# Routing of a mixture-of-experts layer: earlier normalisation, gate products by token, a halved choice, token numbers by ScalarE

**Profiler page.** How to read it: one execution, slowest core, us unless ns; L and a number is a source line. 1 busy time by engine, 2 the same in 40 slices (tenths; PEclk the granted TensorE clock), 3 DMA queues, 4 the chain that set the end, 5 groups by cost and what they waited for, 6 DMA issues and landing times.

```text
span 859.3 us, 18504 instructions
## 1 busy us (share of the span) xinstructions
PE 781.3 (91%) x6083; PEld 657.0 (76%) x6084; DVE 506.8 (59%) x1191; ACT 378.5 (44%) x788; POOL 345.8 (40%) x405
## 2 busy tenths in 40 slices
PE   5899967899999999999998788857789999999997
PEld 4476735889999999999887566644568888888886
DVE  3697873533333333333333899963567777777774
ACT  1365632043333333333320565544237666576663
POOL 2243430545555555555532988831222121221210
PEclk9999988999999999999999999987899999999999
DMA  6990029012222222222226466600440000100100
GB/s 188 380 342 1 2 68 330 20 32 33 35 35 35 35 36 36 37 37 37 37 26 160 98 152 178 108 1 6 99 105 14 20 23 15 26 20 18 24 13 19
DMA packets 78654, 61.88 MB, mean 72 GB/s; under 512 B 46432, under 2 KB 72624, under 8 KB 78480
## 3 DMA queue, kind: packets, MB, share of 16 engines
q1 hardware_dynamic: 65936, 44.69, 17.7%
q0 software_dynamic: 12576, 16.55, 11.0%
q10 hardware_dynamic: 96, 0.04, 0.0%
HBM read 43.40 MB, written 11.57 MB: 64 GB/s over the span
## 4 chain that ended last, share of the span: by engine, by line
PE 68%; DVE 11%; issue 9%; POOL 5%; DMA 4%; ACT 2%; DVEq 1%; SPq 0%; ACTq 0%; POOLq 0%
PE psS L1475 15%; PE psB L1491 14%; PE psP L1280 8%; PE psB L1616 7%; PE psS L1584 7%; DVE experts L936 2%; DMA hn<-d_h,row_i 2%; PE psA L1521 2%; PE psA L1629 2%; PE psS L1533 2%; PE psP L1546 2%; PE psA L1280 1%; PE psS L1354 1%; PE psA L1336 1%; PE psA L1366 1%
## 5 line engine op out<-in xcount | busy, mean ns | idle before, releaser
L1475 PE MATMUL psS<-hT,kblk 128*128 128x128 f32 x1248 | 145.9, 275 | 1.3 <-issue 0.9
L1475 PEld LDWEIGHTS psS<-hT,kblk 128*128 128x128 f32 x1248 | 142.5, 192 | 1.8 <-issue 1.1
L1491 PE MATMUL psB<-experts,hid 128*128 x624 | 141.2, 379 | 0.8 <-DVE y_sb L1101 0.8
L1491 PEld LDWEIGHTS psB<-experts,hid 128*128 128x128 f32 x624 | 115.6, 190 | 15.3 <-issue 1.2
L538 POOL DMA_INDIRECT d_x<-y_sb,carry x39 | 63.1, 1618 | 120.1 <-DVE y_sb L1105 120.1
L312 ACT COPY kblk<-experts 128x1024 f32 x39 | 40.8, 1046 | 125.6 <-PE psS L1475 121.1
L312 DVE COPY kblk<-experts 128x1024 f32 x39 | 27.2, 696 | 109.6 <-PE psS L1475 108.7
L783 ACT ACTIVATE b_all<-psS,experts 128x1024 f32<-128x1024 f32 x64 | 77.4, 1209 | 12.0 <-DVE experts L1221 11.5
L1219 DVE TENSOR_REDUCE experts<-psS 128x1 f32<-128x1024 f32 x64 | 77.6, 1213 | 3.8 <-PE psS L1584 2.2
L1280 PE MATMUL psP<-ident,b_all 128*128 128x128 f32 x512 | 67.8, 276 | 4.8 <-ACT b_all L783 3.9
L1584 PE MATMUL psS<-keys_r,q_r 128*128 128x512 f32 x256 | 69.7, 415 | 0.0
(11 more groups left out here) (227 smaller groups left out, 1413.3 us busy)
## 6 DMA issues: line engine op xcount, KB each, us to landing
experts<-L_ffn_w SPq DMA_DIRECT2D x16, 1024.0 KB, 12.4
experts<-fside_Bx16xSxS SPq DMA_DIRECT2D x16, 512.0 KB, 4.3
keys_r<-keys_r POOLq DMA_DIRECT2D x16, 256.0 KB, 4.4
d_h<-hid SPq DMA_DIRECT2D x8, 256.0 KB, 3.3
d_x<-X SPq DMA_DIRECT2D x8, 256.0 KB, 3.5
q_r<-q_lo_r POOLq DMA_DIRECT2D x32, 64.0 KB, 1.9
out<-X SPq DMA_DIRECT2D x16, 128.0 KB, 1.7
X<-x SPq DMA_DIRECT2D x1, 1536.0 KB, 10.2
```

Of the source, the lines that this page charges most:

```text
L1475: last = pe.matmul(psS[:, r % 2, f * P:(f + 1) * P], w1_now[:, c, f * P:(f + 1) * P], hT[:, r % 2, c, :], start=c == 0, stop=c == KC - 1)
L1491: last = pe.matmul(psB[:, 0:D], hid_T[:, r % 2, f, :], experts[:, bass.ds(e, 1), o:o + D].rearrange("p o n -> p (o n)"), start=f == 0, sto ...
```

**Old kernel.**

| | before |
|---|---|
| median of three runs | 859.44 us (858.41 to 864.35) |
| the profiled execution's own time | 861.0 us |
| its span | 859.3 us |
| busy, share of the span: PE / DVE / ACT / POOL | 91% / 59% / 44% / 40% |
| chain of waits that ended last, by engine: PE / DVE / issue / POOL / DMA | 68% / 11% / 9% / 5% / 4% |
| mean granted TensorE clock | 0.97 |

**Reference program.**

```python
x = x + _L0_xattn_ref(_layernorm(x), ctx, wq, wk, wv, wo, rel_bias)
x = x + _L0_ffn_ref(_layernorm(x), gate_w, w1, b1, w2, b2)
...
def _L0_ffn_ref(x, gate_w, w1, b1, w2, b2):          # TOPK = 2, E = 8, F = 1024
    x_flat = x.reshape(s * b, h)                     # 2048 tokens x 256
    logits = x_flat @ gate_w.T                       # 2048 x 8
    probs = jax.nn.softmax(logits / TEMPERATURE, axis=-1)
    topk_probs, topk_idx = jax.lax.top_k(probs, TOPK)
    hidden = jax.nn.relu(jnp.einsum('th,ehf->tef', x_flat, w1) + b1[None])
    all_out = jnp.einsum('tef,efh->teh', hidden, w2) + b2[None]
    gathered = jnp.take_along_axis(all_out, topk_idx[:, :, None], axis=1)
    return jnp.sum(gathered * topk_probs[:, :, None], axis=1)
```

**Patch.**

- Groups 0 to 3 are normalised within the last two tile steps of the cross attention, with the statistics of tiles 0 to 14 spread over its last six; tiles 14 and 15 get their reciprocal deviation in a third, smaller GpSimd instruction. TensorE transposes groups 0 and 1 and multiplies group 0 ahead of its last output product.
- Gate products are made by token: the transposed rows are the stationary operand and the eight gate columns the moving one, so that logits come out as tokens x experts. The copy of the logits by ScalarE and their transposition back by TensorE go.
- The choice of the two best experts runs in two halves of eight tiles, the first as soon as groups 0 to 3 have their logits. Fourteen filler products are issued after the last gate product.
- The multiplication of in_block by the token numbers moves from GpSimd (two instructions) to ScalarE (one per tile). at_offset is made in two halves, each with its own signal.

```diff
 # GpSimd
-                        if r == NT - 3:
-                            some_rstd(1, 0, 0, TB)
+                    if r == NT - 3:
+                        some_rstd(l, 0, 0, TB)
+                    if l == 0 and r == NT - 1:
+                        some_rstd(0, 1, TB, NT - 2)
...
-            some_rstd(0, 0, 0, EARLY)
-            some_rstd(0, 1, EARLY, NT)
-            pool.wait_ge(G["r_one_hot_set"], 1)
-            for k in range(TOPK):
-                last = pool.tensor_tensor(in_block[:, k * NT:(k + 1) * NT, :], in_block[:, k * NT:(k + 1) * NT, :],
-                                          token16[:, :].unsqueeze(2).to_broadcast([P, NT, NBLK]), ALU.mult)
-            last.then_inc(G["r_in_block_set"], 1)
+            some_rstd(0, 2, NT - 2, NT)
 # ScalarE
-            def r_logitT(g, r):
-                act.wait_ge(G["r_logitT_ps"], g + 1)
-                act.copy(logitT[:, r % 2, :], (psA, psB)[r % 2][0:E, 0:2 * P]).then_inc(G["r_logitT"], 1)
...
+            act.wait_ge(G["r_one_hot_set"], 1)
+            for t in range(NT):
+                slabs = in_block[:, :, :].rearrange("p (k t) n -> p k t n", k=TOPK)[:, :, t, :]
+                last = act.mul(slabs, slabs, token[:, t:t + 1])
+            last.then_inc(G["r_in_block_set"], 1)
 # VectorE, body of the cross attention
+                    if r >= NT - 2:
+                        dve.wait_ge(A["rstd"], 3 * l + 1)
+                        for g in range(r - NT + 2, 2 * (r - NT + 2) + 1):
+                            group_normed(l, g, g)
                     dve.wait_ge(s["o_ps"], base + t + 1)
                     dve.wait_ge(s["scaleT"], base + t + 1)
                     dve.tensor_tensor(oT, psB[:, 0:D].rearrange("p (c n) -> p c n", c=KC), row_scaleT, ALU.mult).then_inc(s["oT"], 1)
...
+                    if l == 0 and r in (NT - 4, NT - 3):
+                        tile_stats(l, 2 * r - TB * 2, 2 * r - TB * 2 + 2)
+                    if r == NT - 1:
+                        group_normed(l, 3, 3)
+                    if l == 0 and r == NT - 2:
+                        tile_stats(l, NT - 4, NT - 2)
+                        tile_moments(l, TB, NT - 2)
+                    if l == 0 and r == NT - 1:
+                        tile_stats(l, NT - 2, NT - 1)
 # VectorE, routing
-            all_normed(0)
-            dve.wait_ge(G["r_logit_ps"], NG)
-            link(dve.tensor_copy(logit[:, :, :], psP[:, 0:NT * E].rearrange("p (t e) -> p e t", e=E)))
+            tile_stats(0, NT - 1, NT)
+            tile_moments(0, NT - 2, NT)
+            dve.wait_ge(A["rstd"], 2)
+            for g in range(TB // 2, NG - 1):
+                group_normed(0, g, g)
+            dve.wait_ge(A["rstd"], 3)
+            group_normed(0, NG - 1, NG - 1)
...
+            def two_best(half):
+                ts = slice(half * TB, (half + 1) * TB)
+                number = iota[:, 0:E].unsqueeze(2).to_broadcast([P, E, TB])
+                dve.wait_ge(G["r_logit_ps"], (half + 1) * NG // 2)
+                link(dve.tensor_copy(logit[:, :, ts], (psP, psB)[half][:, 0:TB * E].rearrange("p (t e) -> p e t", e=E)))
+                left = logit
+                for k in range(TOPK):
+                    over_experts(small[:, k, ts], left[:, :, ts], ALU.max)
+                    link(dve.tensor_tensor(ra[:, :, ts], left[:, :, ts], wide(small[:, k, ts]), ALU.is_equal))
+                    link(dve.scalar_tensor_tensor(ra[:, :, ts], ra[:, :, ts], -float(E), number, ALU.mult, ALU.add))
+                    over_experts(small[:, 4, ts], ra[:, :, ts], ALU.min)
+                    link(dve.tensor_tensor(hot[:, k, :, ts], ra[:, :, ts], wide(small[:, 4, ts]), ALU.is_equal))
...
+                dve.tensor_tensor(hot16[:, :, ts], hot[:, 0, :, ts], hot[:, 1, :, ts], ALU.add).then_inc(G["r_hot16"], 1)
             dve.wait_ge(G["tables_set"], 1)
+            two_best(0)
+            two_best(1)
...
-            last = dve.tensor_tensor(at_offset, offset.unsqueeze(2).to_broadcast([P, TOPK * NT, P]),
-                              iota16[:, :].unsqueeze(1).to_broadcast([P, TOPK * NT, P]), ALU.is_equal)
-            last.then_inc(G["r_at_offset_set"], 1)
+            for k in range(TOPK):
+                n = slice(k * NT, (k + 1) * NT)
+                dve.tensor_tensor(at_offset[:, n, :], offset[:, n].unsqueeze(2).to_broadcast([P, NT, P]),
+                                  iota16[:, :].unsqueeze(1).to_broadcast([P, NT, P]), ALU.is_equal).then_inc(G["r_at_offset_set"], 1)
 # TensorE
+            def gate(g, r):
+                if r == 0:
+                    pe.wait_ge(G["gate_in"], 16)
+                pe.wait_ge(A["hT"], g + 1)
+                for i in range(2):
+                    o = (2 * r + i) % TB * E
+                    for c in range(KC):
+                        last = pe.matmul((psP, psB)[r // (NG // 2)][:, o:o + E], hT_g[r % 2][:, c, i * P:(i + 1) * P], gateT[:, c, :],
+                                         start=c == 0, stop=c == KC - 1)
+                last.then_inc(G["r_logit_ps"], 1)
...
-                    if l == 1 and r == NT - 1:
-                        g_hT(1, 0, 0)
+                    if r == NT - 1:
+                        g_hT(l, 0, 0)
+                        if l == 0:
+                            g_hT(0, 1, 1)
+                            gate(0, 0)
...
-            for g in range(NG):
-                r_body(g, g)
-            r_back(NG - 1, NG - 1)
-            pe.wait_ge(G["r_hot16"], 1)
+            for g in range(1, NG):
+                if g + 1 < NG:
+                    g_hT(0, g + 1, g + 1)
+                gate(g, g)
+            keep_awake(14)
+            pe.wait_ge(G["r_hot16"], 2)
...
             pe.wait_ge(G["r_in_block_set"], 1)
-            pe.wait_ge(G["r_at_offset_set"], 1)
             for n in range(TOPK * NT):
+                if n % NT == 0:
+                    pe.wait_ge(G["r_at_offset_set"], n // NT + 1)
                 pe.matmul(psS[:, 1, 0:NBLK], at_offset[:, n, :], in_block[:, n, :], start=n == 0, stop=n == TOPK * NT - 1)
```

More of the change, by code:

```diff
@@ L32 @@
 X_FIRST = 4
-EARLY = NT - 4
 NG = NT // 2
@@ L125, in build @@
         iota16 = sb("iota16", [P, P], F16)
-        token16 = sb("token16", [P, NT], F16)
+        token = sb("token", [P, NT])
         nblk = sb("nblk", [P, 3, E])
@@ L143, in build @@
                 (hT[:, :, :, :].rearrange("p a c n -> p (a c n)"), hn[:, :, :].rearrange("p a n -> p (a n)"))]
-        logitT = y_sb[0:E, :, :]
         gateT = sb("gateT", [P, KC, E])
@@ L261, in build @@
             y_added r_weight r_weightT_ps r_weightT weights_kept r_to_set
-            tables_set h_out0 h_out1 h_out2 h_out3 r_logitT_ps r_logitT r_logit_ps
+            tables_set h_out0 h_out1 h_out2 h_out3 r_logit_ps
             r_less r_exp r_hot16 r_rank_ps r_rows_ps r_rows_set r_expert_set r_in_block_set r_one_hot_set r_parts_set r_at_offset_set
@@ L434, in _ @@
             pool.iota(iota16[:, :], [[1, P]], base=0, channel_multiplier=0, allow_small_or_imprecise_dtypes=True)
-            pool.iota(token16[:, :], [[P, NT]], base=1, channel_multiplier=1, allow_small_or_imprecise_dtypes=True)
+            pool.iota(token[:, :], [[P, NT]], base=1, channel_multiplier=1, allow_small_or_imprecise_dtypes=True)
             pool.iota(spare_row[:, :], [[1, 1]], base=B * S + 1, channel_multiplier=1, allow_small_or_imprecise_dtypes=True)
@@ L500, in some_rstd @@
             def some_rstd(l, n, t0, t1):
-                pool.wait_ge(A["veps"], 2 * l + n + 1)
+                pool.wait_ge(A["veps"], 3 * l + n + 1)
                 pool.tensor_tensor(inv_std[:, t0:t1], var_eps[:, t0:t1], minus_half[:, :].to_broadcast([P, t1 - t0]), ALU.pow)\
@@ L669, in r_hT @@
                 act.copy(hT_g[r % 2], psS[:, r % 2, 0:2 * D].rearrange("p (c n) -> p c n", c=KC)).then_inc(A["hT"], 1)
-            def r_logitT(g, r):
-                act.wait_ge(G["r_logitT_ps"], g + 1)
-                act.copy(logitT[:, r % 2, :], (psA, psB)[r % 2][0:E, 0:2 * P]).then_inc(G["r_logitT"], 1)
[L675 to L678, removed]
             r_hT(0, 0)
-            steps(act, [0, (1, NG - 1), NG - 1], r_body)
+            steps(act, [(1, NG - 1), NG - 1], r_hT)
             act.wait_ge(G["r_less"], 1)
@@ L888, in tile_moments @@
                 dve.tensor_scalar(var_eps[:, t0:t1], moments2[:, t0:t1, 1], EPS, None, ALU.add).then_inc(A["veps"], 1)
[L890 to L899, removed]
             def group_normed(l, g, r):
@@ L965, in body @@
                     dve.tensor_tensor(oT, psB[:, 0:D].rearrange("p (c n) -> p c n", c=KC), row_scaleT, ALU.mult).then_inc(s["oT"], 1)
[L966 to L969, removed]
+                    if r in (NT - 6, NT - 5):
                         i = (r - (NT - 6)) * TB // 2
                         tile_stats(l, i, i + TB // 2)
-                    if l == 1 and r == NT - 4:
+                    if r == NT - 4:
                         tile_moments(l, 0, TB)
[L974 to L977, removed]
```

(19 more changed lines are left out.)

**Outcome.** Run time went down by 1.2%.

The changed kernel takes 849.57 us (843.98 to 852.39, four runs) where the kernel before takes 860.1 us beside it: a ratio of 0.9875, 95% interval [0.984, 0.9909]. Timed a second time the same kernel gave 847.79 us against 858.95 us, 0.9863 [0.9836, 0.9891]. The ratios are the recorded ones, from fast runs alone, and can differ a little from the quotient of two medians.

What follows compares the result with a forecast made beforehand. Between first cross attention and first gathered block, a serial routing chain, not TensorE throughput, was taken as the bound. Savings of 9.6, 1.4 and 0.9 us, less 1, gave about 10.9 us: 848.5 us, range 845 to 855.

Steps and rivals of the forecast that it cites:

- start of the loop in the drain, shorter loop: Gate loop after the first cross attention: group 0 ahead of the last output product, the rest ending near 132.7; 9.6 us saved.
- half of the choice: Choice of the two best experts: only its second half follows the loop, about 3.4 us for 4.8; 1.4 us saved.
- earlier token products: Token products leave GpSimd's 6.53 us, but weights ready only at 159.43 and equally long TensorE filler let just 0.9 count.
- VectorE's extra work in the drain: Cross attention's drain: extra VectorE work, for which 1 us is taken off the saving.
- the other side: Eight-column products let TensorE's clock fall; loop and fillers at half rate lose 9.6 us and more, near 861 us; chance 0.05.

**Why the prediction was right, and which of its terms were not.**

It forecast 848.5 us, 10.9 less than before, from the start of the gate loop (transposes of normalised rows and gate products) within the cross attention's drain, a shorter loop, half a choice of experts and an earlier end of the token products. Measured were 849.57 us against 860.1, 10.5 less, and 847.79 against 858.95, 11.2 less, in a second timing. The way to the gain was the one forecast. That the number came so near is in part luck, as the terms show:

| term, us saved | forecast | in the traces |
|---|---|---|
| start of the loop in the drain, shorter loop | 9.6 | 11.41 |
| half of the choice | 1.4 | 0.33 |
| earlier token products | 0.9 | 1.43 |
| VectorE's extra work in the drain | -1.0 | -0.78 |
| up to the first block | 10.9 | 12.4 |

The traces are one execution each, and parts of a run that the change does not touch differ by up to 6 us between them (405.1 to 411.1 us from the last block to the end in the eight traces).

**The main cause is the earlier start of the gate loop.** With the normalisation alone put back behind the cross attention the kernel took 860.38 us against 858.91 us of the kernel before (ratio 1.0016): nothing was left of the gain. With the old form of the gate product alone put back it took 847.23 us (0.9851): no loss shows in the median. With both put back it took 855.59 us (0.9966). By the medians the earlier start is worth 8.4 us with the old form and 11 to 13 us with products by token, which do badly when the loop starts late. The rest of the change (choice in two halves, fillers, token products on ScalarE) is what is left when both are put back, some 3 us or 0.3%; the halved choice was not put back alone.

**Why the start is worth more than the wait it removes.** The kernel before let TensorE stand for 4.3 us, and its loop then began at a granted clock of 0.50, which held for 4.1 us; with both parts put back it held for some 4.6 us of the loop. Started in the drain, the loop has the full clock from its first transposes, and two groups' transposes and one gate product are done ahead of the last output product, which starts 1.0 to 1.1 us later for it. In the traces the stretch from the cross attention's last small sum to the first block shrinks from 50.47 to 42.46 us with the old form, and from 53.90 to 39.12 with products by token.

**The loop's term was mis-sized, 9.6 us forecast and 11.41 measured, by two errors that work against each other.** The prediction priced a group by token at about 1.75 us, with 0.15 us an instruction of the products; at full clock a group took 1.28 us and an instruction 0.10. Its sum had no fall of the clock, which stood only among the ways to the other side; the granted clock fell to half, and the products of the last two groups took 1.72 and 1.85 us instead of 0.96. Against 1.28 us a group the fall cost some 1.9 us at the loop's end, an estimate from these rows. What TensorE did before the fall was transposes and products of eight moving columns, without a gap: 6.30 us busy in a window of 6.30, weight loads as well. In all four traces with products by token and the early start the clock fell within the loop; in the one with the old form and the early start it stayed at 1.00. So the saving by token lasts as long as the clock holds. Where the loop started late at half clock, it did not get the full clock back in the one trace taken, took 2.45 us a group and was slower than the old form's 2.08.

The Trainium skill, "TensorE: Matmul & The Clock Gate", section "What's actually happening", says that half rate is the default and activity releases it. The old form's loop agrees (0.50, then 0.97 while busy); the loop by token does not, as it stayed at 0.50 for 20 us while TensorE was busy throughout, and here the measurement holds. The same page of the Trainium skill, section "LDWEIGHTS (loading the stationary operand)", says that a weight load goes by the columns loaded and not by the rows; the trace agrees in direction: a load of 128 columns took 0.19 us from 8 rows as from 128, and one of 8 columns 0.09 us. So a group by token keeps the weight loads as long busy as the products, 6.30 of 6.30 us, and the old form does not (2.25 of 4.00).

**The step that failed is the term for the choice of the two best experts: 1.4 us forecast, 0.33 measured.** VectorE did its half in 3.46 us, as forecast (3.4). But the prediction put the 14 fillers behind the gate products at nothing: they ran at half clock at first, took 4.86 us and held the rank products until 136.02, 1.05 us behind VectorE. With these fillers left out the rank products followed at once, and the first block came 0.98 us earlier.

**The token products were mis-sized the other way: 0.9 us forecast, 1.43 measured.** That the weights would bound them was right: in the changed kernel the weights end at 147.86 and the token products at 146.83. Row products now follow the weights after 0.18 us instead of 1.21, which is 1.03 of the 1.43 and near the forecast. The rest lies in steps that the prediction left as they were: VectorE's chain from rank to weights takes 11.52 us instead of 11.80, as its last instruction takes 0.17 us instead of 0.52, and it starts 0.32 us behind the first rank product instead of 0.44. With the token products put back on GpSimd the stretch grew by 1.45 us, and that instruction took 0.52 us again.

**The 1 us taken off for VectorE's extra work in the drain was about right: 0.78 measured.** It lies ahead of the cross attention's last small sum. The five tile steps up to that sum take 27.41 to 27.42 us in all five traces with the early normalisation and 26.63 to 26.66 in the three with the late one. Behind the sum nothing more is lost: the last addition to x starts after 5.66 us instead of 5.59.

**The forecast of the other side named the right danger.** It put a kernel whose clock falls in the loop at about 861 us. The fall came in part in the changed kernel, over the loop's last 4 us. With the late start the whole loop ran at 0.50 and the kernel measured 860.38 us; there the clock was low before the first eight-column product, and the products did not bring it back.

What stays open: the traces put the products by token 3.34 us ahead of the old form when both start early, and the ratios show no such difference (0.9851 against 0.9875 and 0.9863, all three with intervals that overlap). The untouched stretches vary by more than that; whether the form is worth its 3 us in the time was not settled.

**What to carry to other kernels.**

Where a serial stage follows a pipelined one, start it inside the drain of the first: it removes the wait, and here TensorE entered the stage still at the pipeline's full clock. Look for the price ahead of the place from which you measure: here the last tile steps of the pipeline grew by 0.78 us in all. The products of eight moving columns were the cheaper form only at full clock; read the granted clock of the stretch and not only the busy time, and try the form of a product and its place in time apart from each other. Fillers that stand ahead of needed work have to be sized for half clock, or they hold it up (14 of them took 3.39 us at full clock and 4.86 to 5.85 where they began at half).

**What the runs showed of the hardware that was not expected.**

- A stream without gaps does not keep TensorE's full clock of itself: with transposes and eight-column products the granted clock went from 1.00 to 0.50 some 9.8 us after the first transposes (6.30 of 6.30 us busy before the fall), and in a loop that began at 0.50 it stayed there for 20 us. With 256 moving columns in the gate products the clock stayed at 1.00, or came back 4.1 to 4.6 us after the first transposes.
- The fall came at almost the same distance behind the cross attention's last small sum in three traces of this loop (12.1 to 12.2 us), and at 9.4 us in a run that differed only in a later step.
- GpSimd's token products took far longer beside VectorE's one-hot comparison. In the kernel before, GpSimd's first token product took 5.34 us beside VectorE's comparison of 4096 elements, and the second, of the same size and behind it, 1.22 us; the comparison took 4.42 us. In two instructions the comparison took 4.49 us beside ScalarE's products and 5.52 us beside GpSimd's, where GpSimd's two took 3.2 to 3.3 us each.
